# A GRU decoder with two interleaved groups: a four-term state scan, a new order of gates, and a new order on VectorE

### Which function is being tuned?

```python
def step(h, x_t):
    hid = jnp.broadcast_to(h[:, None, :], (Bn, Sn, Hn))
    combined = jnp.concatenate([hid, enc_hiddens], axis=2)
    score = jnp.tanh(jnp.einsum('bsk,kh->bsh', combined, W_att))
    score = jnp.einsum('bsh,h->bs', score, V_att[:, 0])
    attn = jax.nn.softmax(score, axis=-1)
    context = jnp.einsum('bs,bsh->bh', attn, enc_hiddens)
    inp = jnp.concatenate([x_t, context], axis=1)
    gz, gr, gh = jnp.split(inp @ Wi + b, 3, axis=1)
    rz, rr, rh = jnp.split(h @ Uh, 3, axis=1)
    z = jax.nn.sigmoid(gz + rz)
    r = jax.nn.sigmoid(gr + rr)
    hh = jnp.tanh(gh + r * rh)
    h_new = z * h + (1.0 - z) * hh
    return (h_new, h_new)
_, outs = jax.lax.scan(step, last_hidden, jnp.swapaxes(dec_seq, 0, 1))
```

### What does the change do?

The state scan takes four terms a row (candidate, old state, old state, candidate) where it took three, out of a buffer of its own (`mix_terms`, with MIX now 4), so that the gate's tanh is used as it is and the subtraction on VectorE that made its share is gone; ScalarE writes the candidate to two places, and GpSimd the old state. The candidate gate N is done second and the update gate Z third, on TensorE and VectorE. TensorE issues the state projection of the next half at the end of a half, so that the loop turns after it. On VectorE the state scan stands ahead of the other group's maximum.

```diff
         ALL = 4 * PARTS
         steps = sb("steps", [P, GROUPS, GB, ALL])
         mix_steps = sb("mix_steps", [P, GROUPS, GB, MIX])
+        mix_terms = sb("mix_terms", [P, GROUPS, GB, MIX])
+        minus_halves = sb("minus_halves", [P, GB])
         s_select = sem("s_select")
         s_state = [sem(f"s_state{i}") for i in range(PARTS)]
-        s_neg_h = sem("s_neg_h")
+        s_old_h = sem("s_old_h")
         s_kept = sem("s_kept")
         def state_parts(g):
...
                 e.memset(steps[:, :, :, 0:1], 0.0)
                 e.memset(steps[:, :, :, PARTS:PARTS + 1], 0.0)
-                e.memset(mix_steps[:, :, :, 1:2], 1.0)
+                e.memset(mix_steps[:, :, :, 1:2], -1.0)
+                e.memset(mix_steps[:, :, :, MIX - 1:MIX], 1.0)
+                e.memset(minus_halves[:, :], -0.5)
                 e.affine_select(out=other_batch[:, :], in_=other_batch[:, :], compare_op=ALU.is_ge, fill=-1e30,
                                 base=0, pattern=[[-BLOCK, GB]], channel_multiplier=1).then_inc(s_select, 1)
                 e.wait_ge(s_select, 2)
...
                 for g in range(GROUPS):
                     cond = vecT[:, COND + g * GB:COND + (g + 1) * GB]
                     e.tensor_scalar(state[:, g, 0, :, MIX - 1], cond, -2.0, 1.0, ALU.mult, ALU.mult).then_inc(s_state[0], 1)
-                    e.tensor_scalar(state[:, g, 0, :, 1], cond, -1.0, 1.0, ALU.mult, ALU.mult).then_inc(s_neg_h, 1)
+                    for i in (1, 2):
+                        last = e.tensor_scalar(mix_terms[:, g, :, i], cond, 1.0, 1.0, ALU.mult, ALU.mult)
+                    last.then_inc(s_old_h, 1)
                 second_remainder(e, 0)
             @block.vector
...
                 def two_steps(t):
                     t1 = value(t + 1)
-                    k = [value(t * GROUPS + n) for n in range(6)]
-                    half((1, t, k[2]), (0, t, k[1]))
-                    half((0, t1, k[3]), (1, t, k[2]))
-                    half((1, t1, k[4]), (0, t1, k[3]))
-                    half((0, value(t + 2), k[5]), (1, t1, k[4]))
+                    k = [value(t * GROUPS + n) for n in range(7)]
+                    half((1, t, k[2]), (0, t, k[1]), (0, k[3]))
+                    half((0, t1, k[3]), (1, t, k[2]), (1, k[4]))
+                    half((1, t1, k[4]), (0, t1, k[3]), (0, k[5]))
+                    half((0, value(t + 2), k[5]), (1, t1, k[4]), (1, k[6]))
                 K_END = S * GROUPS
-                half((0, 0, 1), None)
+                half((0, 0, 1), None, (1, 2))
                 with e.Fori(0, S - 2, 2) as t:
                     two_steps(t)
-                half((1, S - 2, K_END - 2), (0, S - 2, K_END - 3))
-                half((0, S - 1, K_END - 1), (1, S - 2, K_END - 2))
-                half((1, S - 1, K_END), (0, S - 1, K_END - 1))
-                half(None, (1, S - 1, K_END))
+                half((1, S - 2, K_END - 2), (0, S - 2, K_END - 3), (0, K_END - 1))
+                half((0, S - 1, K_END - 1), (1, S - 2, K_END - 2), (1, K_END))
+                half((1, S - 1, K_END), (0, S - 1, K_END - 1), None)
+                half(None, (1, S - 1, K_END), None)
             block = mem_c.enter_context(nc.Block())
             @block.gpsimd
             def _(e):
-                def half(att, upd):
+                def half(att, upd, ahead):
                     if upd is None:
                         return
                     g, t, k = upd
...
                     e.tensor_tensor(hall[:, g * GB:(g + 1) * GB, bass.ds(t, 1)],
                                     state[:, g, 0, :, MIX - 1:MIX], halves[:, :].rearrange("p (b o) -> p b o", o=1),
                                     ALU.mult).then_inc(s_kept, 1)
-                    e.tensor_tensor(state[:, g, 0, :, 1], state[:, g, 0, :, MIX - 1], halves[:, :],
-                                    ALU.mult).then_inc(s_neg_h, 1)
+                    e.tensor_tensor(mix_terms[:, g, :, 1:3], state[:, g, 0, :, MIX - 1:MIX].broadcast_to([P, GB, 2]),
+                                    minus_halves[:, :].rearrange("p (b o) -> p b o", o=1).broadcast_to([P, GB, 2]),
+                                    ALU.mult).then_inc(s_old_h, 1)
                 all_steps(e, half)
             @block.tensor
...
                         e.matmul(pair[2 + g][:, HALF + P:2 * HALF], ident_bf[:, :], enc_gate[:, i % B, 0, :],
                                  start=True, stop=True)
-                def half(att, upd):
-                    if att:
+                def half(att, upd, ahead):
+
+                    if att and upd:
                         g, t, k = att
-                        previous_state(g, k)
-                        if not upd:
-                            e.wait_ge(s_reset_zero, 2 * GROUPS)
-                            idle(g, 10)
-                            e.wait_ge(s_others, GROUPS)
-                        else:
-                            idle(g, 2)
+                        idle(g, 2)
                     if upd:
                         g, t, k = upd
                         prob_total(g, k)
                         gate(R, g)
+                        gate(N, g)
                         gate(Z, g)
-                        gate(N, g)
                     if att:
                         g, t, k = att
                         score(g, k, upd[2] if upd else None)
                         idle(g, 0 if upd else 6)
                         input_terms(g, t)
                         state_terms(g, k)
-
+                    if ahead:
+                        g, k = ahead
+                        previous_state(g, k)
+
+                previous_state(0, 1)
+                e.wait_ge(s_reset_zero, 2 * GROUPS)
+                idle(0, 10)
+                e.wait_ge(s_others, GROUPS)
                 all_steps(e, half)
             @block.scalar
             def _(e):
-                def half(att, upd):
+                def half(att, upd, ahead):
                     if att:
                         g, t, k = att
                         e.wait_ge(s_hp_ps, k)
...
                         e.wait_ge(s_arg[R], k)
                         e.activation(reset[:, g, :, 1], arg[:, g, 0, :, TERMS - 1], ACT.Tanh).then_inc(s_tr, 1)
                         e.wait_ge(s_arg[Z], k)
-                        e.activation(tz[:, g, :], arg[:, g, 1, :, TERMS - 1], ACT.Tanh).then_inc(s_tz, 1)
+                        e.activation(mix_steps[:, g, :, 2], arg[:, g, 1, :, TERMS - 1], ACT.Tanh).then_inc(s_tz, 1)
                         e.wait_ge(s_newarg, k)
-                        e.activation(state[:, g, 0, :, 0], new_arg[:, g, :, 1], ACT.Tanh).then_inc(s_new, 1)
+                        e.activation(mix_terms[:, g, :, ::MIX - 1], new_arg[:, g, :, 1:2].broadcast_to([P, GB, 2]),
+                                     ACT.Tanh).then_inc(s_new, 1)
                     if att:
                         g, t, k = att
                         e.wait_ge(s_scored, k)
...
                         g, t, k = upd
                         e.wait_ge(s_inv, k)
                         scan_gate(g, R, k)
+                        scan_gate(g, N, k)
                         scan_gate(g, Z, k)
-                        scan_gate(g, N, k)
                         e.wait_ge(s_tr, k)
                         e.wait_ge(s_arg[N], k)
...
                                              reset[:, g, :, :].rearrange("p b n -> p (b n)"),
                                              arg_new[:, g, :, :].rearrange("p b n -> p (b n)")[:, PARTS - 1::TERMS], 0.0,
                                              ALU.mult, ALU.add).then_inc(s_newarg, 1)
-                        e.wait_ge(s_neg_h, k)
-                        e.wait_ge(s_tz, k)
-                        e.tensor_scalar(mix_steps[:, g, :, MIX - 1], tz[:, g, :], 1.0, None, ALU.subtract).then_inc(s_share, 1)
+                        e.wait_ge(s_old_h, k)
+                    if upd:
+                        g, t, k = upd
+                        e.wait_ge(s_new, k)
+                        e.tensor_tensor_scan(state[:, g, 0, :, :].rearrange("p b n -> p (b n)"),
+                                             mix_steps[:, g, :, :].rearrange("p b n -> p (b n)"),
+                                             mix_terms[:, g, :, :].rearrange("p b n -> p (b n)"), 0.0,
+                                             ALU.mult, ALU.subtract).then_inc(s_state[0], 1)
                     if att:
                         g, t, k = att
                         e.wait_ge(s_score, k)
                         e.tensor_reduce(neg_max[:, g:g + 1], rep_ps[g], AX.X, ALU.max, negate=True).then_inc(s_max, 1)
-                    if upd:
-                        g, t, k = upd
-                        e.wait_ge(s_new, k)
-                        e.wait_ge(s_share, k)
-                        both = state[:, g, 0, :, :].rearrange("p b n -> p (b n)")
-                        e.tensor_tensor_scan(both, mix_steps[:, g, :, :].rearrange("p b n -> p (b n)"), both, 0.0,
```

(5 more changed lines are left out.)

### What did one profiled run look like?

One profiled execution on the slowest core, in us unless ns is written; L12 is line 12 of the kernel. 1 busy time (PEld: TensorE's weight loads), 2 busy tenths in 40 slices (PEclk: granted clock), 3 DMA queues, 4 the chain that ended last, 5 costly groups with the idle time before them and its releaser, 6 DMA issues. The chain is left out here.

```text
span 1091.7 us, 62318 instructions
## 1 busy us (share of the span) xinstructions
PE 953.2 (87%) x24871; PEld 770.9 (71%) x24872; DVE 809.1 (74%) x4268; ACT 610.3 (56%) x2240; POOL 243.7 (22%) x724
## 2 busy tenths in 40 slices
PE   5776539999369999999999999999999999999972
PEld 3554415555138888888888888888888888888861
DVE  4888553444458888888888888888888888888877
ACT  4343213333126666666666666666666666667640
POOL 3443163666511111111111111111111111111110
PEclk9798569999779999999999999999999999999985
DMA  9700822111100000000000000000000000000000
GB/s 290 249 1 1 96 99 37 35 34 29 50 4 2 0 0 0 0 0 0 0 0 0 0 0 0 0 0 0 0 0 0 0 0 0 0 0 0 0 2 19
DMA packets 31603, 25.88 MB, mean 24 GB/s; under 512 B 10205, under 2 KB 24426, under 8 KB 31322
## 3 DMA queue, kind: packets, MB, share of 16 engines
q1 hardware_dynamic: 30074, 22.49, 8.1%
q0 software_dynamic: 1504, 3.09, 0.9%
HBM read 19.91 MB, written 5.66 MB: 23 GB/s over the span
## 5 line engine op out<-in xcount | busy, mean ns | idle before, releaser
L1284 PE MATMUL pair<-prob,enc_gate 128*128 128x24 bf16 x9216 | 271.9, 183 | 0.0
L1284 PEld LDWEIGHTS pair<-prob,enc_gate 128*128 128x128 bf16 x9216 | 250.7, 96 | 4.1
L1236 POOL TENSOR_TENSOR hall<-state,halves 128x4 f32 (+1 forms) x256 | 52.2, 204 | 648.6 <-DVE state L1433 648.6
L1346 ACT ACTIVATE bent<-enc_pre,hp 128x128 f32<-128x128 f32 x512 | 177.7, 394 | 8.4
L1369 DVE TENSOR_TENSOR prob<-prob 128x16 f32<-128x16 f32 x512 | 89.9, 176 | 70.9 <-ACT prob L1361 62.1
L1309 PE MATMUL pair<-enc_gate,ident_bf 128*128 128x384 bf16 x526 | 126.6, 323 | 0.0
L1302 PEld LDWEIGHTS pair<-V_rows,bent 128*32 128x32 f32 x8192 | 120.9, 111 | 0.0
L1395 DVE TENSOR_TENSOR args<-enc_pre,hp 128x256 f32<-128x256 f32 x256 | 108.9, 426 | 13.4 <-ACT hp L1343 13.0
L1302 PE MATMUL pair<-V_rows,bent 128*32 128x1 f32 x8192 | 115.6, 171 | 0.0
L1293 PE MATMUL pair<-bent,V_rows 128*32 128x128 f32 x2048 | 109.1, 285 | 1.6
L1348 ACT ACTIVATE bent<-args 128x256 f32<-128x256 f32 x256 | 102.4, 400 | 0.1
(11 more groups left out here) (244 smaller groups left out, 1683.1 us busy)
## 6 DMA issues: line engine op xcount, KB each, us to landing
W_sb<-in_L_ffn_W_dram SPq DMA_DIRECT2D x8, 1024.0 KB, 9.4
rows<-slots_in SPq DMA_DIRECT2D x31, 64.5 KB, 1.8
slots_in<-zeros SPq DMA_DIRECT2D x1, 1984.0 KB, 20.4
moe_g<-in_L_ffn_gamma_dram SPq DMA_DIRECT2D x1, 1024.0 KB, 20.0
moe_b<-in_L_ffn_beta_dram SPq DMA_DIRECT2D x1, 1024.0 KB, 13.3
gathered<-y_tok SPq DMA_DIRECT2D x8, 128.0 KB, 2.6
resid<-in_x_dram SPq DMA_DIRECT2D x1, 512.0 KB, 4.5
ctx_tok<-in_ctx_dram SPq DMA_DIRECT2D x1, 512.0 KB, 5.7
```

What stands on the lines that cost most here:

```text
L1284: last = e.matmul(gate_copies(c, g), enc_gate[:, g * CHUNKS + q, i, at:at + H], parts.broadcast_to([P, COPIES, PARTS, GB]), start=False, s ...
L1346: e.activation(bent[:, g, j, :], enc_pre[:, g * GB + j, :], ACT.Tanh, bias=hp[:, g, j:j + 1])
```

### How fast was the old version?

| what | value |
|---|---|
| time, median of 3 runs | 1093.68 us (1093.43 to 1096.57) |
| the profiled execution's own time | 1093.53 us |
| its span in the profile | 1091.7 us |
| TensorE matmuls busy, whole span | 953.2 us (87%) |
| VectorE busy, whole span | 809.1 us (74%) |
| ScalarE busy, whole span | 610.3 us (56%) |
| decoder stretch, 345 to 1065 us: TensorE, VectorE, ScalarE busy | 706.00, 607.65, 489.54 of 720 us |
| granted TensorE clock in that stretch | 0.99 of full speed |

### Did it help?

Run time went up by 3.6%.

The changed kernel takes 1133.74 us (median of 4 runs, 1133.13 to 1135.05) against 1094.44 us for the kernel before in the same comparison: a ratio of 1.0358, with a 95% interval of 1.0338 to 1.0378. That is 39.3 us slower.

A forecast was written before the change was run, and what follows sets the result against it. Each decoder half-step is closed by the attention loop from maximum to next maximum. The maximum about 0.13 us later, less 0.03 to 0.04 us at the boundary: about +0.10 us on 256 halves, +26 us, 1120 us, range 1100 to 1142.

The forecast's parts named there:

- the bare shift of the maximum: VectorE: if nothing else moved, the maximum behind the other group's state scan starts at 606.20 instead of 605.84, 0.36 us later.
- what comes back: Before the state scan: candidate gate scanned second gives back some 0.12 us, projected state coming earlier an estimated 0.10 us.
- the candidate gate in second place: VectorE: candidate scan moves from third to second, so reset tanh, candidate scan and tanh start some 0.12 us sooner.
- a reset chain that starts sooner: VectorE: projected state comes earlier, so the args addition no longer delays the denominator and reset scan; estimated 0.10 us.
- the hand-over from tanh to state scan: ScalarE to VectorE: timing kept from the old kernel, tanh at 605.86, scan at 606.10, maximum about 0.10 us after the scan.
- the fourth term of the scan: State scan on VectorE: taking four terms instead of three costs next to nothing.
- the loop's turn: TensorE: moved boundary lets 0.15 us, once in four halves, pass during the wait for probabilities; 0.03 to 0.04 us back per half.
- The strongest way to the other side: Reset chain 0.25 us sooner, maximum no later, boundary's 0.15 us on 63 turns gained: 1084 us; chance of faster 0.10.

### Why was the prediction right in its direction and low in its size?

The prediction was 26 us more, 1120 us; 39.3 us more were measured, 1133.74 us.

**The main cause: the place of the state scan on VectorE.** The loop that closes each half of the decoder runs from the maximum over the exponential, its remainders and the sum over probabilities to the next score and maximum. The change makes that maximum wait for an operation of the other group, which itself waits for a tanh on ScalarE. With only the order of these two put back in the changed kernel, and everything else kept, the time fell from 1133.7 to 1082.2 us, and with only that order changed in the kernel before it rose from 1094.3 to 1174.8 us. In the changed kernel the score product ended at 623.71 us, but the maximum that reads it began at 624.15, 0.11 us behind the start of the state scan. The Trainium skill states ("DVE: scalar operands, raw-bit mode, write accounting and state across instructions", section "Flops that outlive an instruction"): "The DVE's queue is one in-order queue". The trace agrees: the maximum, with its operand ready for 0.44 us, started only behind the scan.

**Right: the bare shift of the maximum.** The prediction put it at 0.36 us if nothing else moved. With the order alone changed it was 2.04 - 1.68 = 0.36 us.

**Right in sum, wrong in parts, and by luck: what comes back.** The prediction gave 0.12 us for the candidate gate in second place and 0.10 us for a reset chain that starts sooner because the projected state comes early, 0.22 us in all. Together the candidate's tanh came forward from 1.70 to 1.49 us after the sum, 0.21 us. But the two are not separate gains. The projected state did come early: the addition that reads it began at 622.20 us, ahead of the sum at 622.26 and not behind it, and the reset scan came 0.13 us forward, from 0.86 to 0.73 us after the sum. In a half of the changed kernel with the maximum put back ahead, the reset scan stayed at 0.85 us and the tanh was at 1.54, 0.16 us forward. With the order alone changed the reset scan came forward as far, to 0.73 us, and the tanh did not move, since the candidate's scan still waited for the last gate product. So, read from these traces, the new order of gates brought about 0.16 us and the earlier reset chain only some 0.05; no run changed the order of gates alone. The changed kernel's trace shows where the rest went: the update gate's scan now waits for the last gate product (ended at 623.35 us, scan at 623.39), and the candidate's last scan stands behind it on VectorE, at 623.52.

**Wrong: the hand-over from tanh to state scan.** The prediction took the distance from the start of the tanh to the start of the scan from the kernel before, 606.10 - 605.86 = 0.24 us, put the maximum 0.10 us behind, and let the fourth term of the scan cost next to nothing. In the changed kernel the scan starts 0.29 to 0.30 us after the tanh and the maximum 0.11 us after the scan. So the maximum is 0.36 - 0.21 + 0.06 = 0.21 us later and not 0.13 (0.14 by the prediction's own terms). The 0.06 us are 0.05 of the hand-over and 0.01 behind it; over 256 halves they are about 15 us, and the prediction, at 1120 us, was 14 us low. For the old three-term scan the 0.24 us were a fair price: put ahead of the maximum, with nothing but the tanh to wait for, it kept them. They were not the price of the four-term scan that replaced it.

**What the 0.06 us are is open.** With the tanh writing one place instead of two, the distance stayed 0.29 us and the time 1135.1 us; with the update gate's tanh left out it was 0.31 us, at 1127.5 us. What remains is the four-term scan itself, with its other operands and waits; these were not tried one by one.

**Right, but not by the move: the loop's turn.** The prediction let the turn's 0.15 us vanish because, with the projection moved ahead of it, the turn passes while TensorE waits for the later probabilities. It did vanish: the half with the turn takes 3.01 us against 3.00 for a plain one. But with the projection put back behind the turn the kernel took 1136.1 us, 2.3 us more, where 63 turns of 0.15 us would be 9.5. In that kernel the turn held TensorE's loads 0.18 us each time, and TensorE still waited for the probabilities in every half. So most of the turn is hidden by that wait, on whichever side of the turn the projection stands.

**The sum with the measured sizes.** The maximum is 0.21 us later, and the way from its start to the next sum is 0.02 us shorter (625.26 - 624.15 = 1.11 instead of 606.97 - 605.84 = 1.13 us), so a plain half is 0.19 us longer. The half with the turn is 0.05 us longer (3.01 against 2.96). Four halves take 3 x 0.19 + 0.05 = 0.62 us more, 0.155 a half; over 256 halves that is 39.7 us, and 39.3 were measured.

**The strongest way to the other side** was a reset chain 0.25 us sooner, so that the maximum is no later than before and the turn's cost is left as gain, priced at 1084 us. Its condition did not come: the reset scan came 0.13 us sooner. The changed kernel with the maximum put back ahead of the scan reaches the same by another way, with the maximum at 1.68 us, and took 1082.2 us, so the price was near.

### What carries over to other kernels?

On an engine that serves two interleaved chains in a fixed order, ask of each operation which chain closes the loop, and do not let an operation of that chain stand behind one that still waits for another engine: here it cost 0.36 us a half by itself. A part of a change that looks costly (four terms, two writes) can be harmless where the loop does not wait for it, while a swap of two lines is the loss, so it pays to put back the order alone before giving up the rest; here that turned 39 us lost into 12 us gained. A distance between two operations read from a trace is the price of those two operations as they stand: here the 0.24 us of a three-term scan became 0.29 to 0.30 with the four-term scan that replaced it, and over 256 halves that was about the whole miss.

### What did the hardware show that was not expected?

A hand-over from ScalarE to VectorE is not one number. In the changed kernel the remainder started 0.04 us after the recorded end of the exponential (exponential 624.51 for 0.27 us, remainder 624.82) and the four-term state scan 0.10 us after the end of the tanh (623.75 and 0.19, scan 624.04); with the order alone changed in the kernel before, the three-term scan started 0.03 us after it (625.68 and 0.21, scan 625.92). The Trainium skill says what lies in such a gap ("Perfetto Trace Analysis", section "Per-instruction lifecycle: what the profiler-reported window actually captures"): the recorded start of a VectorE operation comes after its data prefetch, and the recorded end of its producer before the semaphore is seen everywhere. The trace agrees that a gap is left, 0.03 to 0.10 us; which part of it grew, no run here shows.
